# Value products of an attention kernel in four row groups by four column groups of the TensorE array, with weights spread over two units in place of eight

**Profile.** How to read it: one execution, slowest core, us unless ns; L and a number is a source line. 1 busy time by engine, 2 the same in 40 slices (tenths; PEclk the granted TensorE clock), 3 DMA queues, 4 the chain that set the end, 5 groups by cost and what they waited for, 6 DMA issues and landing times. The chain is left out here.

```text
span 10866.8 us, 214580 instructions
## 1 busy us (share of the span) xinstructions
PE 6947.6 (64%) x69490; PEld 6166.7 (57%) x69490; DVE 5570.6 (51%) x14471; ACT 4341.1 (40%) x11701; POOL 7274.7 (67%) x7454
## 2 busy tenths in 40 slices
PE   6799999999677877777766643444444334444441
PEld 3599999999667766667655533333333233333331
DVE  7744454444577777777765543333333333333333
ACT  1255655556588888888866620000000000000001
POOL 0177777777777777777765517777777377777773
PEclk7555555555688888988887765555555555555555
DMA  2222222222477777777788842222222212222222
GB/s 88 74 92 87 93 87 91 93 85 93 125 206 206 206 206 206 206 206 206 206 167 151 151 93 54 52 53 52 53 52 53 54 50 52 53 52 53 52 53 71
DMA packets 501652, 1163.31 MB, mean 107 GB/s; under 512 B 180374, under 2 KB 255880, under 8 KB 474762
## 3 DMA queue, kind: packets, MB, share of 16 engines
q0 software_dynamic: 356992, 870.57, 31.6%
q1 hardware_dynamic: 142188, 280.07, 7.3%
q10 hardware_dynamic: 1949, 4.33, 0.1%
HBM read 1114.61 MB, written 46.26 MB: 107 GB/s over the span
## 5 line engine op out<-in xcount | busy, mean ns | idle before, releaser
L1402 POOL DMA_INDIRECT arena<-h_tab,sortbuf x3232 | 3069.7, 950 | 1326.5 <-issue 974.9
L1483 PE MATMUL psum<-arena 128*128 128x128 f32 x6464 | 1669.8, 440 | 2419.6 <-DMA arena<-h_tab,sortbuf 1722.0
L1483 PEld LDWEIGHTS psum<-arena 128*128 128x128 f32 x6464 | 1436.7, 327 | 2652.7 <-issue 2651.3
L638 POOL DMA_INDIRECT recs<-arena x1616 | 1747.2, 1081 | 1033.5 <-DVE arena L749 565.2
L942 ACT ACTIVATE arena<-arena,sortbuf 128x256 f32<-128x256 f32 x4864 | 2002.4, 494 | 539.5 <-PE psum L1131 528.1
L1451 DVE TENSOR_SCALAR arena<-iota,arena,keepbuf 128x128 f32<-128x128 f32 x3232 | 1119.0, 369 | 1658.6 <-PE psum L1483 1246.8
L1119 PE MATMUL psum<-arena 128*128 128x128 f32 x9728 | 1484.5, 316 | 692.2 <-DVE arena L1023 486.4
L1119 PEld LDWEIGHTS psum<-arena 128*128 128x128 f32 x9728 | 1386.6, 226 | 834.0 <-issue 624.0
L1412 ACT ACTIVATE sortbuf<-keepbuf 128x8 int32 x404 | 84.1, 208 | 3967.7 <-PE psum L1483 3946.4
L922 POOL DMA_INDIRECT sortbuf<-kv_tab,sortbuf x1216 | 1153.7, 949 | 408.4 <-issue 347.4
L774 PE MATMUL psum<-arena 128*128 128x49 f32 x3232 | 1069.8, 431 | 52.3 <-ACT arena L668 52.3
(11 more groups left out here) (256 smaller groups left out, 8909.2 us busy)
## 6 DMA issues: line engine op xcount, KB each, us to landing
arena<-node_row SPq DMA_DIRECT2D x101, 1024.0 KB, 4.7
arena<-r_row SPq DMA_DIRECT2D x101, 1024.0 KB
arena<-h_tab,sortbuf POOLq DMA_INDIRECT x3232, 2.5
recs<-arena POOLq DMA_INDIRECT x1616
sortbuf<-kv_tab,sortbuf POOLq DMA_INDIRECT x1216
keepbuf<-kv_tab,sortbuf POOLq DMA_INDIRECT x912
kv_tab<-arena SPq DMA_DIRECT2D x49, 256.0 KB, 2.0
q_tab<-arena SPq DMA_DIRECT2D x49, 128.0 KB, 1.9
```

The lines of the kernel that those rows point to most:

```text
L638: nc.gpsimd.indirect_dma_start(recs, bass.IndirectOffsetOnAxis(ap=addr[b][:, t:t + 1], axis=0), rec[b][:, t:t + 1], None).then_inc(s_sc[b] ...
L1402: nc.gpsimd.indirect_dma_start(rows_in[t], None, h_tab[layer], bass.IndirectOffsetOnAxis(ap=idx[u][:, t % GE:t % GE + 1], axis=0)).then_in ...
L1483: nc.tensor.matmul(PS[t // GE][:, 0:P], ohw[t % 4], rows_in[t], start=t % GE == 0, stop=t % GE == GE - 1).then_inc(s_mm, 1)
```

**Starting point.**

| | before |
|---|---|
| median of 3 runs | 10872.23 us (10870.13 to 10875.35) |
| the profiled execution's own time | 10868.58 us |
| its span in the profile | 10866.8 us |
| busy: PE / PEld / DVE / ACT / POOL | 6947.6 / 6166.7 / 5570.6 / 4341.1 / 7274.7 us |
| mean granted TensorE clock | 0.625 of full speed |
| DMA, mean over the span | 107 GB/s |
| DMA queue of instructions | 495 packets, 8.11 MB |

**Task.**

```python
Q = (node_features @ Wq.T + bq).reshape(-1, NUM_HEADS, HEAD_DIM)     # 6250 nodes, 8 heads of 32
K = (node_features @ Wk.T + bk).reshape(-1, NUM_HEADS, HEAD_DIM)
V = (node_features @ Wv.T + bv).reshape(-1, NUM_HEADS, HEAD_DIM)
scores = jnp.einsum('ehd,egd->ehg', Q[src], K[tgt]) * scale          # 206250 edges
attn = jax.nn.softmax(scores, axis=-1)
msg = jnp.einsum('ehg,egd->ehd', attn, V[tgt]).reshape(-1, HIDDEN_DIM)
msg = msg + edge_emb[edge_types]
out_e = msg @ Wo.T + bo
messages = jax.ops.segment_sum(out_e, src, num_segments=N_NODES)
x = _layernorm(x + messages, axis=-1)
...
x = _layernorm(x + two_graph_convolutions(x, ...), axis=-1)
```

**Change tried.** The 128 slots of a tile are split into four row groups of 32 slots, that is two units each. Each product of 128 slots by 64 columns becomes four products of 32 slots by 16 columns, one in each row group, each into a PSUM bank of its own (banks 2 to 5). So a step has 128 products in place of 32, on 16 tiles of the array. ScalarE spreads the weights with two activations in place of eight; the mask of two columns is folded from the mask of eight on GpSimd. The sums come out of four banks in one activation, half a batch at a time, and the products of the next half batch wait for that; the evacuation now stands ahead of the spreading of the same step. Type counts and node sums now share bank 7 and get waits for that, and the projection moves to bank 6.

```diff
--- before.py
+++ after.py
@@ -810,8 +810,8 @@
         exs = [carve(at + 512 + 256 * i, 256) for i in range(2)]
         atT = [carve(at + 1024 + 256 * i, 256) for i in range(2)]
         at += 1536
-        em = [carve(at + 2048 * i, 2048).rearrange("p (j g u h) -> p j g u h", j=4, g=H, u=8) for i in range(2)]
-        at += 4096
+        em = [carve(at + 512 * i, 512).rearrange("p (j g u h) -> p j g u h", j=4, g=H, u=2) for i in range(2)]
+        at += 1024
         ys = carve(at, 1024)
         at += 1024
         wobd = carve(at, H * 512).rearrange("p (h c) -> p h c", h=H)
@@ -833,6 +833,8 @@
         cntT = spare(8656, P)[0:12]
         ebobd = spare(8784, 512)[0:12]
         um = spare(9360, 8)
+        uh = spare(9368, 4)
+        uq = spare(9372, 2)
 
         s_k4 = sem("s_l0_masks")
         s_k4v = sem("s_l0_zeroed")
@@ -855,6 +857,7 @@
         s_em = sem("s_weights_spread")
         s_pv = sem("s_values_summed")
         s_ye = sem("s_sums_out")
+        s_gope = sem("s_values_go_on")
         s_ct4 = sem("s_types_counted")
         s_cte = sem("s_type_counts_out")
         s_w = sem("s_projected")
@@ -894,8 +897,10 @@
                 ks.link(nc.gpsimd.memset(um, 1.0))
                 ks.link(nc.gpsimd.affine_select(out=um, in_=um, compare_op=ALU.is_ge, fill=0.0, base=0,
                                                 pattern=[[-SL, 8]], channel_multiplier=1))
-                ks.do(nc.gpsimd.affine_select(out=um, in_=um, compare_op=ALU.is_ge, fill=0.0, base=SL - 1,
-                                              pattern=[[SL, 8]], channel_multiplier=-1))
+                ks.link(nc.gpsimd.affine_select(out=um, in_=um, compare_op=ALU.is_ge, fill=0.0, base=SL - 1,
+                                                pattern=[[SL, 8]], channel_multiplier=-1))
+                ks.link(nc.gpsimd.tensor_tensor(uh, um[:, 0:4], um[:, 4:8], ALU.add))
+                ks.do(nc.gpsimd.tensor_tensor(uq, uh[:, 0:2], uh[:, 2:4], ALU.add))
 
                 def queries(par, column):
                     nc.gpsimd.indirect_dma_start(q_in[par], None, q_tab,
@@ -938,8 +943,8 @@
                     act.wait_ge(s_at, q + 1)
                     ge(act, s_pv, q - 1)
                     w4 = atT[par].rearrange("p (g j h) -> p j g h", g=H, j=4)
-                    for u in range(8):
-                        last = nc.scalar.activation(em[par][:, :, :, u, :], w4, ACT.Copy, scale=um[:, u:u + 1])
+                    for u in range(2):
+                        last = nc.scalar.activation(em[par][:, :, :, u, :], w4, ACT.Copy, scale=uq[:, u:u + 1])
                     last.then_inc(s_em, 1)
 
                 def spread(m, gi, half, par):
@@ -956,35 +961,37 @@
                 def sums_out(batch, half):
                     act.wait_ge(s_pv, batch * 16 + half * 8 + 8)
                     ge(act, s_w, batch)
-                    nc.scalar.activation(ys[:, 512 * half:512 * half + 512], PS[2 + half], ACT.Copy).then_inc(s_ye, 1)
+                    to = ys[:, 512 * half:512 * half + 512].rearrange("p (k r f) -> p r k f", k=8, r=4)
+                    frm = psum[:, 2 * 512:6 * 512].rearrange("p (r x) -> p r x", r=4)[:, :, 0:128].rearrange("p r (k f) -> p r k f", k=8)
+                    nc.scalar.activation(to, frm, ACT.Copy).then_inc(s_ye, 1)
 
                 def counts_out(batch):
                     ge(act, s_w, batch)
                     act.wait_ge(s_ct4, batch * 2 + 2)
-                    nc.scalar.activation(cntT, PS[6][0:12, 0:P], ACT.Copy).then_inc(s_cte, 1)
+                    nc.scalar.activation(cntT, PS[7][0:12, 0:P], ACT.Copy).then_inc(s_cte, 1)
 
                 def projected_out(batch):
                     act.wait_ge(s_w, batch + 1)
                     ge(act, s_sel, batch)
-                    nc.scalar.activation(wout, PS[5], ACT.Copy).then_inc(s_we, 1)
+                    nc.scalar.activation(wout, PS[6], ACT.Copy).then_inc(s_we, 1)
 
                 def body(i, first=False, last=False):
                     for k in range(16):
                         q = i * 16 + k
                         if not (last and k == 15):
                             exps(q + 1, (k + 1) % 2)
-                        expand(q, k % 2)
                         if k == 1 and not first:
                             sums_out(i - 1, 1)
-                        if k == 10:
+                        if k == 9:
                             sums_out(i, 0)
+                        expand(q, k % 2)
                         if k % 2 == 1 and not (last and k >= 11):
                             spread(i * 8 + (k + 5) // 2, i * 4 + (k + 5) // 4, ((k + 5) // 2) % 2, ((k + 5) // 4) % 2)
                         if k == 9:
                             if not first:
                                 projected_out(i - 1)
                             counts_out(i)
-                act.wait_ge(s_k4, 3)
+                act.wait_ge(s_k4, 5)
                 act.wait_ge(s_k4v, 6)
                 spread(0, 0, 0, 0)
                 spread(1, 0, 1, 0)
@@ -1122,24 +1129,27 @@
 
                 def values(q, half, slot, k):
                     par = k % 2
-                    bank = PS[2 + k // 8]
                     pe.wait_ge(s_em, q + 1)
                     if k % 8 == 0:
-                        ge(pe, s_ye, half - 1)
+                        ge(pe, s_ye, half)
+                    pe.sem_inc(s_gope, 1)
                     for g in range(H):
                         for j in range(4):
-                            last = nc.tensor.matmul(bank[32 * j:32 * j + 32, 64 * (k % 8):64 * (k % 8) + 64],
-                                                    ring[slot][:, j, HD + D * g:HD + D * g + D], em[par][:, j, g].rearrange("p u h -> p (u h)"),
-                                                    start=g == 0, stop=g == H - 1)
+                            for r in range(4):
+                                rows = slice(32 * r, 32 * r + 32)
+                                last = nc.tensor.matmul(PS[2 + r][32 * j:32 * j + 32, 16 * (k % 8):16 * (k % 8) + 16],
+                                                        ring[slot][rows, j, HD + D * g:HD + D * g + D], em[par][rows, j, g].rearrange("p u h -> p (u h)"),
+                                                        start=g == 0, stop=g == H - 1)
                     last.then_inc(s_pv, 1)
 
                 def types(b, h):
                     pe.wait_ge(s_un, b * 2 + h + 1)
                     if h == 0:
                         ge(pe, s_cte, b)
+                        ge(pe, s_add, b * 4 - 4)
                     for k in range(8):
                         at_ = (8 * h + k) * 8
-                        last = nc.tensor.matmul(PS[6][0:12, at_:at_ + 8], typ[h][:, k].rearrange("p j y -> p (j y)"), um, start=True, stop=True)
+                        last = nc.tensor.matmul(PS[7][0:12, at_:at_ + 8], typ[h][:, k].rearrange("p j y -> p (j y)"), um, start=True, stop=True)
                     last.then_inc(s_ct4, 1)
 
                 def project(b, part):
@@ -1149,13 +1159,14 @@
                     y3 = ys.rearrange("p (m h) -> p h m", h=H)
                     if part < 4:
                         for h in (2 * part, 2 * part + 1):
-                            nc.tensor.matmul(PS[5], y3[:, h, :], wobd[:, h, :], start=h == 0, stop=False)
+                            nc.tensor.matmul(PS[6], y3[:, h, :], wobd[:, h, :], start=h == 0, stop=False)
                     else:
                         pe.wait_ge(s_cte, b + 1)
-                        nc.tensor.matmul(PS[5], cntT, ebobd, start=False, stop=True).then_inc(s_w, 1)
-
-                def nodes(b):
+                        nc.tensor.matmul(PS[6], cntT, ebobd, start=False, stop=True).then_inc(s_w, 1)
+
+                def nodes(b, counted):
                     pe.wait_ge(s_we, b + 1)
+                    pe.wait_ge(s_cte, b + 1 + counted)
                     pe.wait_ge(s_slt, b + 1)
                     ge(pe, s_add, b * 4)
                     for j in range(4):
@@ -1173,12 +1184,12 @@
                             if 4 <= k <= 8:
                                 project(i - 1, k - 4)
                             if k == 10:
-                                nodes(i - 1)
+                                nodes(i - 1, 1)
                         if k == 0:
                             types(i, 1)
-                        if k == 11 and not last:
+                        if k == 15 and not last:
                             types(i + 1, 0)
-                pe.wait_ge(s_k4, 3)
+                pe.wait_ge(s_k4, 5)
                 pe.wait_ge(s_k4v, 6)
                 pe.wait_ge(s_wt, 128)
                 types(0, 0)
@@ -1192,7 +1203,7 @@
                 values(NQ - 1, NBT * 2 - 1, 7, 15)
                 for part in range(5):
                     project(NBT - 1, part)
-                nodes(NBT - 1)
+                nodes(NBT - 1, 0)
 
         if stop == 4:
             dump(nc, ctx, dbg, [acc[:, 0:2048]])
```

**Outcome.** Change in run time: +24.9%.

The kernel after takes 13582.14 us (median of 6 runs, 13575.38 to 13595.87) against 10872.59 us before: a ratio of 1.2493, 95% interval 1.2477 to 1.251. The addition of some 2,710 us lies in the attention stage: its scores run from 2,898 to 6,334 us of the span before and from 2,903 to 9,039 us after, 2,700 us longer.

A forecast was written before the change was run, and what follows sets the result against it. TensorE was to bound attention at 7.4 us a step against GpSimd's 5.3: 1,020 us over some 486 steps plus about 40 in the last fifth gave 11,930 us; half the low-clock risk moved it to 12,000, range 10,860 to 13,600.

The forecast's parts named there:

- What the change removes: Attention stage, ScalarE: six of eight spreading activations, about 3 us per step, lie off the path, so no gain expected.
- Who becomes the limit: Attention stage: TensorE needs 7.4 us a step, 2.1 us above GpSimd's 5.3, so the kernel gets slower; chance 0.78.
- The split of the stage into 486 steps at GpSimd's pace and a slower last fifth: Attention stage: some 486 steps add 1,020 us, the last fifth, at 7.1 us a step before, about 40 us more.
- the price of an instruction: TensorE's products: 256 records a step at 16 to 18 ns each, issue and weight load included, take about 4.3 us.
- a stretch of 64 records between waits: TensorE's products before the change: 64 records took 1.15 us at the full clock, 18 ns a record.
- a low clock: TensorE in attention: scores 3.76 us, 20 to 25 ns a record, step near 11 us; half the risk moves forecast to 12,000.
- The sum behind the 13,600 us: Attention stage at the lower clock: a step near 11 us was said to bring the time near 13,600 us.
- The strongest way to the other side: TensorE's products: 16-column records under 9 ns, products at most 2.3 us, time stays 10,870 us; chance within 0.2%: 0.18.
- Its own sum, with the other terms of the forecast: TensorE's step: products at most 2.3 us, scores 1.95, projection and counts 0.7, lost 0.5; claimed within GpSimd's 5.3 us.

**Why the prediction missed the size.**

**Main cause.** After the change the attention stage runs at the rate at which TensorE's stored instructions come in, one packet of 16 KB every 4.4 us (271 in 1,200 us). A step has 276 records with as many weight loads, 552 instructions where there were some 170, and takes 10.0 us for them, against the 5.3 us at which GpSimd issues its gathers. Over some 486 steps 4.7 us are 2,280 us; the last 122 steps grow from 7.1 to 11.0 us, 470 us more; together 2,750 us, where 2,710 us were measured. Three comparisons show it. The same number of instructions without any row group (the 64 columns of each product issued as four times 16) took 13,615 us, within 0.3% of the change's 13,582. With about half the instructions the kernel took 11,087 us when half of the products were left out, and 11,081 us when all were kept in two bytes. And as much executed work from a hardware loop, with a quarter of the products' instructions stored, lost the long stops and took 12,593 us. Where the packets came later, every 4.95 us in the last fifth of the stage, the step grew to 11.0 us; in the looped kernel it stayed at 8.6.

**What the change removes: right.** I held that six spreading activations fewer on ScalarE would bring nothing, since GpSimd sets the pace. With the products of three of the four row groups left out, and so as many products as before, the kernel took 10,845.68 us against 10,846.97 us for the kernel before. The whole of the change's gain on ScalarE, there from 1018.81 us busy of 1,200 to 494.62, was off the path.

**Who becomes the limit: right, TensorE.** The direction and the engine were forecast. The split of the stage into 486 steps at GpSimd's pace and a slower last fifth serves for the measured time too: with the measured steps it gives 2,750 us where 2,710 were measured.

**The step that failed: the price of an instruction.** The forecast gave TensorE 7.4 us a step: 4.3 us of products, 1.95 us of scores, 0.7 us of the rest and 0.5 us lost, each record of a product at 16 to 18 ns. It had no term for the supply of instructions, and so it had what TensorE loses besides its work at 0.5 us where 2.7 us were measured. I took the price from a stretch of 64 records between waits, 18 ns a record, that is 9 ns an instruction. The likely reason that it misled, which no run tests by itself, is that so short a stretch had its instructions already at hand. In the long run an instruction cost 18 ns and a record 36 (10.0 us for 552 instructions), twice as much.

The work came out near the forecast, 7.3 us against 6.95, only because two errors cancel, which is luck. The products took 2.99 us (359.2 us of three groups over 120 steps), 12 ns a record and not 16 to 18. The scores took 3.26 us (391.5 us over 120 steps), not 1.95. The 1.95 us was their time in a stretch at the full clock. Even before the change their mean was 2.35 us (529.4 us over 225.4 steps) at a granted clock of 0.90, and after it the clock was 0.70. TensorE's groups from 4,000 to 5,200 us, the scores before, then scores and products after (busy, mean ns of one, idle before):

```profile
L1119 PE MATMUL psum<-arena 128*128 128x128 f32 x3600 | 529.4, 308 | 267.2 <-DVE arena L1023 211.8 <-issue 35.9 <-DVE arena L1031 19.2
L1126 PE MATMUL psum<-arena 128*128 128x128 f32 x1920 | 391.5, 386 | 35.7 <-issue 35.3
L1140 PE MATMUL psum<-arena,sortbuf 32*32 32x16 f32 x15360 | 188.3, 200 | 147.1 <-issue 140.5
L1140 PE MATMUL psum<-arena,keepbuf 32*32 32x16 f32 x11559 | 129.0, 197 | 106.2 <-issue 103.7
L1140 PE MATMUL psum<-arena 32*32 32x16 f32 x3840 | 41.9, 198 | 34.5 <-issue 33.9
```

The idle time in front of the products, 288 us over 120 steps, is 2.4 us a step, and 278 of it is "issue".

**The clock: no cause of its own here.** The forecast named a low clock as the way to a step near 11 us and to 13,600 us, and 13,582 us were measured. That they meet is luck. With the columns split and no row groups the clock was 0.89 and the step still 9.96 us. The sum behind the 13,600 us is off as well: 11 us a step in place of 5.3 and, in the last fifth, 7.1 gives about 14,100 us, and 13,600 us belongs to a step of 10.2. TensorE's work would be the next limit: with the long stops gone, in the looped kernel, it was 7.4 us a step at a clock of 0.71, still above 5.3. How much of that is the low clock's was not tried.

**The strongest way to the other side did not come.** That way was a record under 9 ns on the 16 tiles, with the products at 2.3 us at most and the time unchanged. (Its own sum, with the other terms of the forecast, gives 5.45 us, slightly above the 5.3.) Between the stops the records did flow at 9 ns, in the mean at 12. Cheaper ones would not have helped: the 552 instructions came in over 10.0 us.

**What could have been read before.** The page before already showed 8.11 MB in the queue of instructions, and the trace 184 packets in 1,200 us of this stage, one in 6.5 us. The trace also showed TensorE idle for 5.1 and 4.3 us, put down to "issue", ahead of the first scores after a turn of the large loop:

```profile
5202.77 3.77 PE L1119 MATMUL psum<-arena 128*128 128x128 f32 x16 [5.07 <-issue]
...
5289.52 3.40 PE L1119 MATMUL psum<-arena 128*128 128x128 f32 x16 [4.31 <-issue]
```

If such a gap, 4.7 us in the mean, is taken as the time of one packet of some 256 instructions, a step that needs 552 instructions takes 10.1 us. That is an estimate from likeness, not shown by a run of its own; the value agrees with the measured 10.0 us.

The Trainium skill, "TensorEngine Tiling (Array Packing)", section "Key Properties", says that different tiles load weights and multiply in parallel. The traces agree: 256 records of 16 columns took 2.99 us on 16 tiles, at a clock of 0.70, and 5.55 us (668.6 us over 120.5 steps) on the four column groups, at 0.89.

The Trainium skill, "TensorEngine Tiling (Array Packing)", section "Instruction Overhead", puts about 60 cycles on each matmul and advises against tiling from a dimension that is already small. The traces agree in kind: with 128 rows and four column groups, a record of 16 columns took 5.55 us / 256 = 22 ns, no less than the 18 to 19 ns of one of 64 columns. The amount does not agree on 16 tiles: 60 cycles at 2.4 GHz are, as an estimate, 25 ns, and a record took 12 ns there in the mean, so the overhead does not add up from one record to the next.

**What to carry to other kernels.**

Before a product is cut into more and smaller ones, count the stored instructions that the engine needs per step of its loop and hold them against the rate that the profile's instruction queue has shown; here the ceiling was one 16 KB packet in 4.4 us, 18 ns an instruction, with 32-row and with 128-row products alike, and one in 4.95 us where the gathers kept the DMA engines busier. Idle time put down to "issue" in the midst of a row of records without waits, returning after a fixed number of records (256 or 128 here), is the mark of it. Where the ceiling binds, fewer instructions help: about half as many brought 13,582 us down to 11,081 and 11,087. A short hardware loop helps too: it gave 12,593 us, and its turns cost 0.15 to 0.2 us each.

**What the runs showed of the hardware that I had not expected.**

- Where TensorE waited for instructions throughout, the queue brought one packet of 16 KB in 4.26 to 4.43 us: 271 packets in 1,200 us after the change and with the split columns, 282 with half the gathers. With half of the instructions, where TensorE waited only in places, there were 264 and 265. The queue's share of the DMA engines was only 1.4 to 1.6% at that.
- A loop of 64 matmul and weight-load instructions was run again without such packets: 113 in 1,200 us, though TensorE executed 38,742 records, more than in any other run.
- The gathers slow the packets somewhat. In the first four fifths a packet came 4% sooner with 62 in place of 112 GB/s. In the last fifth it came 12% later than there, at 101 GB/s but with the DMA engines at 0.51 in place of 0.39; with half the gathers left out it came every 4.39 us there and not every 4.95.
- The granted clock was 0.70 with products of 32 rows by 16 columns on 16 tiles, with long stops (0.70) and without (0.71), and 0.89 with products of 128 rows by 16 columns. Why it differs is open.
